# A transformer layer on eight cores: h rounded in one pass, the mask as a product, weights and transposes reordered

### What is the reference?

```python
def _act_quant(x, bits=8):
    qb = float(2 ** (bits - 1) - 1)
    scale = qb / jnp.clip(jnp.max(jnp.abs(x), axis=-1, keepdims=True), EPS, None)
    x_dq = jnp.clip(jnp.round(x * scale), -qb, qb) / scale
    return x + jax.lax.stop_gradient(x_dq - x)

def _weight_quant(w):
    s = jnp.clip(jnp.mean(jnp.abs(w)), EPS, None)
    w_dq = jnp.clip(jnp.round(w / s), -1.0, 1.0) * s
    return w + jax.lax.stop_gradient(w_dq - w)
...
# attention
cq = _t5_layer_norm(x @ w_dq, gamma_q)
q = cq @ w_uq
ckv_kr = x @ w_dkv
...
scores = jnp.where(causal, -jnp.inf, scores)
attn = jax.nn.softmax(scores, axis=-1)
...
# feed-forward
h = _bitlinear(hidden_states, w_up, bits)
h = jnp.square(jax.nn.relu(h))
out = _bitlinear(h, w_down, bits)
...
x = _layernorm(x + attention(x))
x = _layernorm(x + feed_forward(x))
```

### Which lines change?

- The first two weights are loaded as f32 at the head of the SyncE queue, ahead of x, and converted on VectorE and ScalarE; before, GpSimd's queue converted them on the way and the third piece of x waited for them. Three of the constants are loaded later.
- In a diagonal pair, an additive mask (0 or -1e6) is accumulated into the scores by a product with the identity; the multiplication on VectorE is gone.
- The transposes of equal shape in `turn` stand together.
- The weight pieces of the feed-forward part stand earlier in the stream, its first four are made ternary at blocks 2 to 5, and two more ring buffers exist (five instead of three in that part). Residual loads 6 and 7 move to GpSimd's queue, the reload of x1 to ScalarE's.
- h is formed as psum times relu(psum), with no row scale (the scale goes in squared at the rounding). The rounding adds 128 and writes bfloat16, VectorE for one half of the columns and ScalarE for the other, and the copies after the transposes take 128 off; int32 and the pass on GpSimd are gone.
- The turns of x blocks 6 and 7 move by a few products.

```diff
-STREAM += [("ws", k) for k in range(48, 64)] + [("wf", k) for k in range(NPC)]
+for k in range(48, 64):
+    STREAM.append(("ws", k))
+    if k in (53, 56, 59, 62):
+        STREAM.append(("wf", (k - 53) // 3))
+STREAM += [("wf", k) for k in range(4, NPC)]
+N3 = STREAM.index(("wf", 7))
 SLOT, LAND, PRIOR = {}, {}, {}
-_uses, _user = [0] * 5, [None] * 5
+_uses, _user = [0] * 7, [None] * 7
+_last3 = [(p - N5) % 3 for p in range(N3 - 3, N3)]
 for _p, _it in enumerate(STREAM):
-    _s = _p % 5 if _p < N5 else (_p - N5) % 3
+    if _p < N5:
+        _s = _p % 5
+    elif _p < N3:
+        _s = (_p - N5) % 3
+    else:
+        _s = ([5, 6] + _last3)[(_p - N3) % 5]
...
+                s.dma_start(out=wdkvf[:], in_=wdkv_t).then_inc(wdkv_landed, 16)
+                s.dma_start(out=wdqf[:], in_=wdq_t).then_inc(wdq_landed, 16)
                 for item in STREAM[:N5]:
-                    if item == ("x", 2):
-                        s.wait_ge(wts, NWTS)
                     piece(item)
...
-                s.wait_ge(dve3, c("dve3", "xint", 4))
-                s.wait_ge(spilled[0], 16)
-                residual(6)
-                piece(("wf", 2))
-                s.wait_ge(dve3, c("dve3", "xint", 5))
-                s.wait_ge(spilled[1], 16)
-                residual(7)
-                for k in range(3, 39):
-                    piece(("wf", k))
-                s.wait_ge(pe4_, c("pe", "up", 7, 7))
-                for t in range(4):
-                    s.wait_ge(spilled[t], 16)
-                    s.dma_start(out=y2[4 + t][:], in_=x1_dram[t * P:(t + 1) * P, :]).then_inc(res_landed[t], 16)
-                for k in range(39, NPC):
-                    piece(("wf", k))
+                for item in STREAM[N5 + 6:]:
+                    if item == ("wf", 7):
+                        s.wait_ge(pool3, c("pool3", "xq", 6))
+                    elif item == ("wf", 8):
+                        s.wait_ge(pool3, c("pool3", "xq", 7))
+                    piece(item)
...
-                p.dma_start(out=wdkvb[:], in_=wdkv_t).then_inc(wts, 16)
-                p.dma_start(out=wdqb[:], in_=wdq_t).then_inc(wts, 16)
...
-                    for n in {5: (0, 1), 6: (2,), 7: (3,)}.get(t, ()):
+                    for n in {2: (0,), 3: (1,), 4: (2,), 5: (3,)}.get(t, ()):
                         clip(n)
-                for n in range(4, 32):
-                    clip(n)
-                def hround(q):
-                    for half in range(2):
-                        p.wait_ge(dve4_, c("dve", "hint", q, half))
-                        p.tensor_scalar(hb[q][:, half * D:(half + 1) * D], ints[half][:], 127.0, -127.0,
-                                        op0=ALU.min, op1=ALU.max).then_inc(pool4_, 1)
-                        c.up("pool", "h", q, half)
-                for n in range(32, 35):
-                    clip(n)
-                for q in range(OWN):
-                    hround(q)
-                    for n in {0: (35,), 4: (36, 37, 38, 39)}.get(q, ()):
-                        clip(n)
-                for n in range(40, NPC):
+                    if t in (4, 5):
+                        p.wait_ge(spilled[t - 4], 16)
+                        p.dma_start(out=y1[t + 2][:], in_=x_own[(t + 2) * P:(t + 3) * P, :]
+                                    ).then_inc(xres_landed[t + 2], 16)
+                for n in range(4, NPC):
...
-                        e.transpose(psb[64:128, 4 * 1024 + 512 + j * P:4 * 1024 + 512 + (j + 1) * P],
-                                    krb[:, j * 64:(j + 1) * 64], iden[:])
                     o_ = 2 * ((r % 2) * 1024 + 896)
-                    e.transpose(psb[:, o_:o_ + P], cqb[:], iden[:]).then_inc(pe1, 1)
+                    e.transpose(psb[:, o_:o_ + P], cqb[:], iden[:])
+                    for j in range(4):
+                        i = e.transpose(psb[64:128, 4 * 1024 + 512 + j * P:4 * 1024 + 512 + (j + 1) * P],
+                                        krb[:, j * 64:(j + 1) * 64], iden[:])
+                    i.then_inc(pe1, 1)
...
-                        i = e.matmul(ps[:, at0 + o_:at0 + o_ + w], Kf[:, ko:ko + P], rhs, start=True, stop=True)
+                        i = e.matmul(ps[:, at0 + o_:at0 + o_ + w], Kf[:, ko:ko + P], rhs, start=True, stop=not p_.diag)
+                        if p_.diag:
+                            i = e.matmul(ap3(ps, at0 + o_, [[4096, P], [w // 4, 4], [1, 32]]), iden[:],
+                                         ap3(maskb, 0, [[32, P], [0, 4], [1, 32]]), start=False, stop=True)
                     i.then_inc(pe2, 1)
                     c.up("pe2", "s", k)
                 def values(k):
                     p_ = PAIRS[k]
                     e.wait_ge(act2, c("act2", "exp", k))
-                    if p_.diag:
-                        e.wait_ge(dve2, c("dve2", "mask", k))
...
-                xturn(6)
                 for q in range(OWN):
-                    if q == 4:
+                    up(0, q)
+                    if q == 0:
+                        xturn(6)
+                    if q == 3:
                         xturn(7)
-                    if q == 6:
+                    if q == 5:
...
-                    done(v.tensor_tensor(cols, rl[k % 2][:], rl[k % 2][:], op=ALU.mult), "h", ic, q)
-                    own()
-                    done(v.tensor_reduce(hm[:, q * 8 + ic:q * 8 + ic + 1], cols, axis=AX.X, op=ALU.max))
+                    done(v.tensor_reduce(hm[:, q * 8 + ic:q * 8 + ic + 1], bank(q), axis=AX.X, op=ALU.max))
+                    done(v.tensor_tensor(cols, bank(q), rl[k % 2][:], op=ALU.mult), "h", ic, q)
                 def hround(q):
                     own()
                     done(v.tensor_reduce(sc[:, 40 + q:41 + q], hm[:, q * 8:q * 8 + 8], axis=AX.X, op=ALU.max))
                     own()
-                    scale(sc[:, 40 + q:41 + q], 8 + q, done, own)
+                    done(v.tensor_scalar(sc[:, 8 + q:9 + q], sc[:, 40 + q:41 + q], sc[:, 40 + q:41 + q], sq1[:, q:q + 1],
+                                         op0=ALU.mult, op1=ALU.mult))
+                    own()
+                    done(v.tensor_scalar(sc[:, 8 + q:9 + q], sc[:, 8 + q:9 + q], float(EPS), None, op0=ALU.max))
+                    own()
+                    done(v.reciprocal(sc[:, 24 + q:25 + q], sc[:, 8 + q:9 + q]))
+                    own()
+                    done(v.tensor_scalar(sc[:, 24 + q:25 + q], sc[:, 24 + q:25 + q], sq127[:, q:q + 1], None, op0=ALU.mult),
+                         "hscale", q)
                     done(v.tensor_scalar(srow2[:, q:q + 1], sc[:, 8 + q:9 + q], sdnv[:], 1.0 / 127.0, op0=ALU.mult, op1=ALU.mult))
                     own()
-                    for half in range(2):
-                        if q:
-                            v.wait_ge(pool4_, c("pool", "h", q - 1, half))
-                        done(v.tensor_scalar(ints[half][:], hb[q][:, half * D:(half + 1) * D], sc[:, 24 + q:25 + q], 127.0,
-                                             op0=ALU.mult, op1=ALU.mult), "hint", q, half)
+                    done(v.tensor_scalar(hb[q][:, 0:D], hb[q][:, 0:D], sc[:, 24 + q:25 + q], 128.0, op0=ALU.mult, op1=ALU.add),
+                         "hround", q)
                 def hcopy(q):
                     for r in (0, 2):
                         v.wait_ge(pe4_, c("pe", "hT", q, r))
-                        done(v.tensor_copy(hb[q][:, r * 1024:(r + 1) * 1024], bankb(q)), "hT", q, r)
+                        done(v.tensor_scalar(hb[q][:, r * 1024:(r + 1) * 1024], bankb(q), 128.0, None, op0=ALU.subtract),
+                             "hT", q, r)
...
+                wint_at = {(0, 0): (4, 5), (0, 1): (6,), (0, 2): (7,), (7, 2): (36, 37), (7, 4): (38, 39)}
+                for ic in range(1, 7):
+                    for k in range(4):
+                        wint_at[ic, 2 * k] = (4 * (ic + 1) + k,)
+                for k in range(4):
+                    wint_at[6, 2 * k + 1] = (32 + k,)
...
-                    if k < OWN:
-                        a.wait_ge(dve3, c("dve3", "xrow", q))
-                    done(a.activation(rl[k % 2][:], bank(q), AF.Relu, scale=srow1[:, q:q + 1]), "relu", ic, q)
+                    done(a.activation(rl[k % 2][:], bank(q), AF.Relu), "relu", ic, q)
+                def hround(q):
+                    a.wait_ge(dve4_, c("dve", "hscale", q))
+                    done(a.activation(hb[q][:, D:IFF], hb[q][:, D:IFF], AF.Relu, scale=sc[:, 24 + q:25 + q], bias=up128[:]),
+                         "hround", q)
                 def hcopy(q):
                     for r in (1, 3):
                         a.wait_ge(pe4_, c("pe", "hT", q, r))
-                        done(a.activation(hb[q][:, r * 1024:(r + 1) * 1024], bankb((q + 1) % 8), AF.Copy), "hT", q, r)
-                for ic in range(8):
+                        done(a.activation(hb[q][:, r * 1024:(r + 1) * 1024], bankb((q + 1) % 8), AF.Relu, bias=dn128[:]),
+                             "hT", q, r)
+                def reload(t):
```

(119 more changed lines are left out.)

16 lines of the change are left out of this document (5 added, 11 removed), and 3 rows, old and new, of the table wint_after.

### What did one profiled run look like?

The page is one execution under the profiler, slowest core; times in us unless marked ns, Lnnn a source line. Parts: engine busy times, 40 slices in busy tenths (PEclk is TensorE's granted clock), DMA queues, the critical chain, the costliest instruction groups (busy, mean ns, idle before and its releaser), DMA issues.

```text
span 1187.0 us, 17357 instructions; the slowest of 8 cores (1178.7 to 1187.0 us)
## 1 busy us (share of the span) xinstructions
PE 1006.7 (85%) x5344; PEld 477.8 (40%) x5344; DVE 742.2 (63%) x1108; ACT 462.5 (39%) x525; POOL 328.1 (28%) x191
## 2 busy tenths in 40 slices
PE   1688776798999999989995979999957399999996
PEld 1466532333333333334442424444423154444442
DVE  0477756877776677627787287777795245351544
ACT  0165574778898998944420121212211021000000
POOL 2777302111111212001133132223275231433200
PEclk9899877999999999999998989999987699999998
DMA  8999801578698988657664154443440701644333
GB/s 210 337 336 333 287 1 36 198 272 307 235 300 300 318 283 299 256 178 249 247 214 176 62 187 142 161 159 143 149 170 20 263 1 72 213 147 166 148 133 152
DMA packets 34357, 233.22 MB, mean 196 GB/s; under 512 B 4576, under 2 KB 4960, under 8 KB 6496
## 3 DMA queue, kind: packets, MB, share of 16 engines
q1 hardware_dynamic: 30528, 222.31, 53.7%
q10 hardware_dynamic: 3456, 8.50, 2.0%
q0 software_dynamic: 288, 1.31, 0.7%
HBM read 220.83 MB, written 12.58 MB: 197 GB/s over the span
## 4 chain that ended last, share of the span: by engine, by line
PE 65%; DVE 9%; DMA 9%; issue 7%; ACT 6%; POOL 2%; SPq 1%; DVEq 0%; ACTq 0%; POOLq 0%
PE ps L739 35%; PE ps L590 9%; PE ps L606 7%; PE ps L684 7%; DMA ring<-x_pc 5%; ACT e L1275 4%; PE ps L621 2%; DMA wdqb<-wdq_t 2%; DVE ring L1038 2%; DMA ring<-w_pc 1%; DVE hb L1102 1%; PE ps L729 1%; DVE e L948 1%; POOL xT L390 1%; DMA ring<-wo_pc 1%
## 5 line engine op out<-in xcount | busy, mean ns | idle before, releaser
L1275 ACT ACTIVATE e<-ps,negB 128x1024 bf16<-128x1024 f32 (+2 forms) x288 | 287.7, 1042 | 52.8 <-PE ps L590 50.6
L739 PE MATMUL ps<-wq,xqT 128*128 128x512 bf16 x1024 | 231.6, 390 | 19.6 <-POOL wq L413 19.6
L739 PE MATMUL ps<-wq,hb 128*128 128x512 bf16 x1024 | 224.3, 381 | 2.6 <-POOL wq L413 2.6
L413 POOL TENSOR_SCALAR wq<-ring 128x2048 bf16<-128x2048 int32 x64 | 127.5, 2001 | 284.7 <-DVE ring L1038 199.0
L590 PE MATMUL ps<-q,kf 128*128 128x512 bf16 (+1 forms) x576 | 165.2, 369 | 17.6 <-ACT e L1275 13.7
L606 PE MATMUL ps<-e,zt 128*128 128x512 bf16 (+1 forms) x576 | 165.7, 370 | 13.3 <-DVE e L948 12.2
L739 PEld LDWEIGHTS ps<-wq,xqT 128*128 128x128 bf16 x1024 | 101.9, 100 | 147.2 <-issue 33.5
L739 PEld LDWEIGHTS ps<-wq,hb 128*128 128x128 bf16 x1024 | 100.3, 98 | 123.8 <-issue 6.0
L402 POOL CAST wob<-ring 128x2048 bf16<-128x2048 f32 x32 | 61.1, 1912 | 267.0 <-DMA ring<-wo_pc 156.1
L1324 ACT ACTIVATE rl<-ps,srow 128x512 f32<-128x512 f32 x64 | 43.9, 687 | 215.8 <-PE ps L739 91.4
L684 PE MATMUL ps<-wp,q 128*128 128x512 bf16 x512 | 113.1, 382 | 0.0
(11 more groups left out here) (132 smaller groups left out, 999.2 us busy)
## 6 DMA issues: line engine op xcount, KB each, us to landing
ring<-w_pc SPq DMA_DIRECT2D x128, 1024.0 KB, 6.5
ring<-x_pc SPq DMA_DIRECT2D x32, 1024.0 KB, 13.9
ring<-wo_pc SPq DMA_DIRECT2D x32, 1024.0 KB, 9.5
out_own<-y SPq DMA_DIRECT2D x8, 1024.0 KB, 3.9
y<-x_own SPq DMA_DIRECT2D x4, 1024.0 KB, 7.4
yt<-x_own SPq DMA_DIRECT2D x4, 1024.0 KB, 9.0
x_dram<-yt ACTq DMA_DIRECT2D x4, 1024.0 KB, 4.5
y<-x_dram SPq DMA_DIRECT2D x4, 1024.0 KB, 10.9
```

The lines of the kernel that those rows point to most:

```text
L413: p.tensor_scalar(wq[n % 8][:], ringi[SLOT[("wf", n)]][:], 1.0, -1.0, op0=ALU.min, op1=ALU.max).then_inc(pool4_, 1)
L739: i = e.matmul(bank(q), act_of(k), wq[n % 8][:, k % 4 * 512:(k % 4 + 1) * 512], start=start and k == 0, stop=stop and k == 15)
L1275: a.activation(E[k % 3][:, 0:p_.width], ps[:, at0:at0 + p_.width], AF.Exp, scale=CSC, bias=negB[:, p_.n:p_.n + 1]).then_inc(act2, 1)
```

### How fast was the old version?

| | before |
|---|---|
| time, median of 3 (range), us | 1188.87 (1188.81 to 1189.38) |
| the profiled execution, us | 1188.71 |
| its span on the slowest core, us | 1187.0 |
| spans of the 8 cores, us | 1178.7 to 1187.0 |
| TensorE (PE) busy | 1006.7 us, 85% |
| VectorE (DVE) busy | 742.2 us, 63% |
| ScalarE (ACT) busy | 462.5 us, 39% |
| GpSimd (POOL) busy | 328.1 us, 28% |

### What was predicted before the run?

The prediction took the start as bound by loads and attention's identity products as in a stretch bound by TensorE. Start 10, border 36, entry 16 and attention 4 sum to 66 us: 1188.9 becomes about 1123 us, range 1107 to 1143.

### What happened to the run time?

Run time went down by 6.4%.

The kernel after took 1112.32 us (median of 4 runs, 1111.78 to 1114.15), the kernel before 1189.12 us (4 runs, 1188.81 to 1189.88). The ratio is 0.9356 with a 95% interval of 0.934 to 0.9372, that is 76.8 us less. The profiled execution's span is 1112.6 us on core 3; the cores lie between 1103.7 and 1112.6 us. In some executions the cores of one half of the chip, or of both, run at a lower clock and take longer; the ratios leave these out, and are used instead of medians in what follows.

A forecast was written before the change was run, and what follows sets the result against it.

The forecast's parts named there:

- Border: Between up and down products: one pass on each of two engines, earlier weights and the moved reload save 36 us.
- Start: First 25 us, bound by loads: weights ahead of x and nothing held back take about 10 us off.
- Attention: Diagonal pairs: 12.2 us of mask waits go, about 128 identity products cost 8.5 us; net 4 us off.
- Entry to the feed-forward part: TensorE's 22.2 us wait for ternary weights, nearly all here: earlier first four pieces and cheaper squaring take 16 us off.
- The way to slower: Shortened waits all return as TensorE waiting on VectorE, identity products cost 8.5 us: 1197 us; chance of slower 0.02.

### Why was the prediction right, and what in it was not?

The prediction was 1123 us in a range of 1107 to 1143, and 1112.3 us was measured. The main cause of the measured 76.8 us is the border between the up and the down product: from the first to the last turn of h it fell from 112.6 to 72.4 us on the mean of the cores, 40.2 us, and TensorE's waits for the turns from 42.7 to 6.6 us. Attention gave 15.4 us more, and the stages between them 14.0.

**Border, 36 us forecast.** The forecast took the 42.7 us of waits for the copies around the turns less 7 us that the turns keep. 6.6 us stayed, so the waits gave 36.1 us. The other 4.1 us of the 40.2 fit the clock: in a window around the border the granted clock was 0.85 of full speed before, with 45.3 of 151 us idle, and 1.00 after, with 6.6 of 85 idle. Before, the 32 products right behind the waits of 13.90 and 18.82 us took 1.7 and 1.8 us longer than 32 in a steady stretch:

```profile
893.37 8.80 PE L739 MATMUL ps<-wq,xqT 128*128 128x512 bf16 x32
...
940.95 8.90 PE L739 MATMUL ps<-wq,hb 128*128 128x512 bf16 x32
...
952.45 7.07 PE L739 MATMUL ps<-wq,hb 128*128 128x512 bf16 x32
```

The sum had no term for that. Of the 3.4 us that the down product gained after the border, 2.6 are waits for ternary weights at 1011 and 1014 us that are gone; the forecast had counted them at the entry.

Which of the changed parts gave the 40 us was told too simply: the copies stood behind four passes of h over VectorE and GpSimd and behind a held load queue. Runs that put parts back on top of each other in the kernel after gave for the border: a GpSimd pass over h, with VectorE on both halves, 9.9 us; the square from SBUF 3.2; later weight conversions and the held queue together 7.8; three ring buffers instead of five -0.7; the int32 tiles 5.2. That makes 25.4 of 40.2. Moving the reload off SyncE's queue in the kernel before took 9.1 us off this stretch.

The missing 14.8 us fit the order of work on ScalarE, which the forecast did not name. Before, its copies of a turned block stood behind a relu of a later block, and this relu waited for VectorE. With all of the above put back, but this order left as it is after, TensorE waited 0.8 us for ScalarE's copies, against 25.3 us before, of which 14.0 stayed when only the held queue was freed; 9.3 us of waits for weights stood in the border instead. That is argued from the traces: no run changed this order alone, and where the maximum of h is taken, the relu's row scale and the place of later weight conversions still differed from the kernel before too. So the cause of this third of the border's gain stays open.

**Start, 10 us forecast, 1.0 measured.** The step that failed reads 195 GB/s in the first 25 us, against 330 in the next 45, as a queue that stood half idle. The figure counts what is written: the two loads that convert on the way show as 1.31 MB for 2.62 MB of f32 read. On core 3 the first 25 us carried 194 GB/s before and 261 after, 4.85 and 6.53 MB; without those two weights 3.54 and 3.91 MB, which is 0.37 MB or 1.1 us at 336 GB/s. The busy share of the DMA engines in that window, 86 and 87% on this core, said the same. With the old start put back alone the kernel took 2.5 us more, within the overlap of the intervals.

**Attention, 4 us forecast, 15.4 measured.** The forecast took 12.2 us of waits for the mask less 8.5 us for 128 products with the identity. Both prices were near (the value product's waits fell to 0.5 us; the products start 0.05 to 0.06 us apart from the next one, about 7 us in all), but the sum charged them as if TensorE were the limit throughout. TensorE's idle time in attention fell from 44.3 of 355 us to 30.1 of 338.6, and its busy time from 310.7 to 308.5 us with 128 products more, as its clock there rose from 0.96 to 0.98 (core 7 before, core 3 after, each its trace's slowest). The new products took time in which it had been waiting or slow. With the mask back on VectorE alone attention took 353.2 us and the kernel 16 us more, which leaves about nothing of it to the grouped transposes or the start.

**Entry to the feed-forward part, 16 us forecast.** The forecast took the 22.2 us of waits for ternary weights as nearly all at the entry (19.6 were) and 16 us as what earlier pieces and cheaper squaring remove. The stretch to the first turn and the gap before it gave 18.4 us; the output stage lost 4.4 us, so 14.0 remain. The forecast did not see the loss: VectorE works in program order and now waits, between two blocks, up to 5.4 us for a weight piece that has not landed, and the output product waits for VectorE. With the first four pieces late again that stage took 117.0 us instead of 121.6, and the stretch up to the first turn 11.4 us more. Over the three stages (output product, gap, stretch to the first turn) that kernel took 350.5 us, against 344.2 after and 358.2 before: the early pieces are worth 6.3 of the 14.0 us on balance. The other 7.7 us belong to the rest of the change there, which was not taken apart. Cheaper squaring can be a part: with the square from SBUF, beside GpSimd's passes over h, the stretch to the first turn grew by 2.0 us, which is hardly more than the difference between runs.

The sum of 66 us thus came near 77 in part by luck: a start that was priced 9 us too high was outweighed by attention, 11 us better than its term, and by the clock. The way to slower, all waits coming back as waits on VectorE, did not occur: VectorE's busy time fell by 75 us.

The square's price has a mechanism that the traces show. Shortest, median and longest of all 64 squares of 128x512, in ns, before (both inputs in SBUF) and after (one in PSUM):

```profile
L1102 DVE TENSOR_TENSOR hb<-rl x64: 679/1138/2379, 676.6 to 962.2; 128x512 bf16<-128x512 f32 x64
...
L1097 DVE TENSOR_TENSOR hb<-ps,rl x64: 673/680/684, 642.8 to 891.0; 128x512 bf16<-128x512 f32 x64
```

Before, the 27 squares that no GpSimd instruction overlapped took 0.68 or 0.69 us each; of the 37 others 32 took 1.58 to 2.38 us. With GpSimd's passes put back into the kernel after, the 64 squares still took 0.67 to 0.68 us, and up to 2.07 us once their input from PSUM was replaced by one in SBUF.

The Trainium skill, "SBUF — State Buffer", section "SBUF: two separate sides", says that VectorE and GpSimd share one pair of ports as an exclusive lock for the whole instruction, and that a VectorE operation with two inputs in SBUF contends for it with a GpSimd operation that reads SBUF. These rows agree with it. The Trainium skill, "PSUM — Partial Sum Buffer", section "Engine vs sequencer instructions", calls the queues of ScalarE, VectorE and GpSimd "strict FIFO"; ScalarE's wait of 26.47 us before a relu, with a copy that TensorE needed standing behind it, agrees.

### What carries over to other kernels?

Where three engines hand blocks to each other, follow each engine's program order: a copy that TensorE needs should not stand behind work that waits for a later block or for a load. Price a narrow product by the idle time that it falls into as well as by its length, and a removed wait by the clock that comes back. A load rate in a profile says little about a queue while part of the loads convert; look at the DMA engines' busy share beside it.

### What did the runs show that was not expected?

Two more ring buffers were worth nothing in the border with its parts put back (92.6 us with three, 93.3 with five), though a held queue stood in it. And parts put back one after another (the passes over GpSimd, the square from SBUF, the later weights with the held queue, three buffers, the int32 tiles) returned only 25.4 of 40.2 us. The difference that was left and that TensorE's waits point to is the order of work on ScalarE, an engine that is busy for less than half of the span.
